# Layer 3's norm, gates and feed-forward in one stage, with later chunks' norm and later thirds' gates between the products

### What is the reference?

```python
x = x + _L3_ffn_ref((_layernorm(x, axis=-1))[None], ...)[0]

def _L3_ffn_ref(x, ...):            # cut to its sense
    g = softmax(x @ gW + gb)        # 4 experts, the best 2 kept and weighed again by a softmax
    s = relu(relu(x @ sW1 + sb1) @ sW2 + sb2) @ sW3 + sb3
    h = relu(einsum('baf,efh->ebah', x, eW1) + eb1)     # 256 -> 128
    h = relu(einsum('ebah,ehg->ebag', h, eW2) + eb2)    # 128 -> 64
    o = einsum('ebag,ego->ebao', h, eW3) + eb3          # 64 -> 256
    return s + sum over experts of weight * o
```

### What was edited?

The classes LN (this use), Gates and FFN3 are replaced by one class, Tail. It takes the norm of chunks 0 and 1 and the gates of the first third (two chunks, 904 rows, in eight tiles of 113 rows) first, and then goes through the six chunks of the feed-forward part, written out without a hardware loop. Between the products of chunks 0 and 2 stand the norms of chunks 2, 3 and 4, 5; between those of chunks 1 and 3 the gates of the second and third third. The product tiles go round four PSUM banks where they had six; banks 4 and 5 are for the norm and the gates, 6 and 7 for the last products. The wait for the split weights stands behind the first third's gates. The arithmetic is the same.

```diff
-        class Gates:
...
-        class LN:
...
-        class FFN3:
...
+        class Tail:
+            GT = CW // 4
+            GR = 8
             a = BIG[:, W3N:W3N + 9 * CW].rearrange("p (t n) -> p t n", t=9)
             hi = BIG[:, W3N + 9 * CW:W3N + 9 * CW + 9 * CW // 2].bitcast(F16).rearrange("p (t n) -> p t n", t=9)
             lo = BIG[:, W3N + 9 * CW + 9 * CW // 2:W3N + 18 * CW].bitcast(F16).rearrange("p (t n) -> p t n", t=9)
             hwx = BIG[:, W3N + 18 * CW:W3N + 20 * CW].rearrange("p (t n) -> p t n", t=2)
             wh = BIG[:, 0:W3N // 2].bitcast(F16)
             wl = BIG[:, W3N // 2:W3N].bitcast(F16)
...
+            E = E3
+            def __init__(self, before, weights):
+                self.ln = Stage("seq", mean=CH, d=CH, sq=CH, var=CH, sd=2 * CH, rs=CH, nt=2 * CH, y=CH, hi=CH, lo=CH)
+                self.gate = Stage("seq", lg=3, cw=3, fm=3, a=12, tr=CH, rh=CH, rl=CH)
+                self.st = Stage("last", bc=CH, hm=9 * CH, ha=9 * CH, hw=2 * CH, hi=9 * CH, lo=9 * CH, yd=CH, ev=CH)
+                self.before, self.weights = before, weights
+                self.done = [self.st.end("ev")]
+            @staticmethod
+            def spots(c):
+                return (0, 1) if c == 1 else (4, 5)
+            def small(self, i):
+                return R2[0:self.GT, 12 * CW + 32 * i:12 * CW + 32 * i + 32].rearrange("p (t e) -> p t e", e=self.E)
             def bias(self, i):
                 name, o = (("sb1", i) if i < 2 else ("eb1", i - 2) if i < 6 else ("sb2", 0) if i == 6
...
             def pe(self, pe):
                 after(pe, *self.before)
...
+                n, g, s, wh, wl = self.ln, self.gate, self.st, self.wh, self.wl
+                def mean(c):
+                    if c > 1:
+                        n.wait(pe, "d", c)
+                        g.wait(pe, "rl", c // 2 * 2)
+                    for f in range(FT):
+                        mm = pe.matmul(ps[:, self.spots(c)[0], 0:CW], meanf, xT[:, f, chunk(c)], start=f == 0, stop=f == FT - 1)
+                    mm.then_inc(n["mean"], 1)
+                def var(c):
+                    n.wait(pe, "sq", c + 1)
+                    if c > 1:
+                        n.wait(pe, "nt", 2 * c - 1)
+                    for f in range(FT):
+                        mm = pe.matmul(ps[:, self.spots(c)[1], 0:CW], meanf, ln_sq[:, c % 2, f, :], start=f == 0, stop=f == FT - 1)
+                    mm.then_inc(n["var"], 1)
+                def logits(x):
+                    n.wait(pe, "lo", 2 * x + 2)
+                    a, w = _ROWS["gb"]
+                    for t in range(self.GR):
+                        out = ps[0:self.GT, 4, t * self.E:(t + 1) * self.E]
+                        cs = slice(x * THIRD + t * self.GT, x * THIRD + (t + 1) * self.GT)
+                        for f in range(FT):
+                            ws = slice(2 * D + f * self.E, 2 * D + (f + 1) * self.E)
+                            mm3(pe, out, XH[:, f, cs], XL[:, f, cs], WH[:, ws], WLo[:, ws], start=f == 0)
+                        pe.matmul(out, ones16[:, 0:self.GT], rowh[:, a:a + w], start=False, stop=False)
+                        mm = pe.matmul(out, ones16[:, 0:self.GT], rowl[:, a:a + w], start=False, stop=True)
+                    mm.then_inc(g["lg"], 1)
+                def turn(x):
+                    g.wait(pe, "fm", x + 1)
+                    n.wait(pe, "nt", 4 * x + 3)
+                    for b in range(2):
+                        for j in range(4):
+                            mm = pe.transpose(ps[0:self.E, 5 - b, j * self.GT:(j + 1) * self.GT], self.small(4)[:, 4 * b + j, :],
+                                              ident[0:self.GT, 0:self.GT])
+                        mm.then_inc(g["tr"], 1)
+                def tile(c, i, terms):
+                    if 9 * c + i >= 4:
+                        s.wait(pe, "ha", 9 * c + i - 3)
+                    out = ps[:, i % 4, 0:CW]
+                    for k, (at, (bh, bl)) in enumerate(terms):
+                        mm = mm3(pe, out, wh[:, at:at + P], wl[:, at:at + P], bh, bl, start=k == 0, stop=k == len(terms) - 1)
+                    mm.then_inc(s["hm"], 1)
+                for z in (mean, var):
+                    for c in range(2):
+                        z(c)
+                logits(0)
+                turn(0)
+                after(pe, self.weights)
+                for c in range(CH):
                     X = [(XH[:, f, chunk(c)], XL[:, f, chunk(c)]) for f in range(FT)]
                     H = [(self.hi[:, t, :], self.lo[:, t, :]) for t in range(9)]
...
+                    ahead = c % 2 == 0 and c + 2 < CH
+                    gates = (c + 1) // 2 if c % 2 and c + 1 < CH else None
+                    if c == 0:
+                        n.wait(pe, "nt", 3)
                     for i in range(2):
...
+                        if c and i == 0:
+                            s.wait(pe, "lo", 9 * c)
+                            s.wait(pe, "hw", 2 * c)
+                        tile(c, i, [(W3["sW1"] + f * D + i * P, X[f]) for f in range(FT)])
+                    if ahead:
+                        mean(c + 2)
                     for e in range(4):
...
+                        tile(c, 2 + e, [(W3["eW1"] + f * 512 + e * P, X[f]) for f in range(FT)])
+                    if ahead:
+                        var(c + 2)
+                        mean(c + 3)
+                    if gates:
+                        logits(gates)
+                    s.wait(pe, "lo", c * 9 + 2)
+                    tile(c, 6, [(W3["sW2"] + f * P, H[f]) for f in range(FT)])
                     for p in range(2):
...
+                        s.wait(pe, "lo", c * 9 + 4 + 2 * p)
+                        tile(c, 7 + p, [(W3["eW2"] + e * P, H[2 + e]) for e in (2 * p, 2 * p + 1)])
+                    g.wait(pe, "rl", c // 2 * 2 + 2)
+                    s.wait(pe, "ha", c * 9 + 8)
                     for p in range(2):
                         for i, cw in enumerate((cwh, cwl)):
...
+                            mm = pe.matmul(ps[:, (1, 2)[p], 0:CW], sel2[:, p * P:(p + 1) * P], cw[:, chunk(c)],
                                            start=i == 0, stop=i == 1)
                     mm.then_inc(s["bc"], 1)
...
+                    s.wait(pe, "ev", c)
                     for f in range(FT):
                         out, fs = ps[:, 6 + f, 0:CW], slice(f * P, (f + 1) * P)
...
+                        mm3(pe, out, b2h[:, 3, fs], b2l[:, 3, fs], cwh[:, chunk(c)], cwl[:, chunk(c)], start=True)
                         a = _ROWS["sb3"][0] + f * P
                         pe.matmul(out, rowh[:, a:a + P], ones16[:, 0:CW], start=False, stop=False)
                         pe.matmul(out, rowl[:, a:a + P], ones16[:, 0:CW], start=False, stop=False)
...
+                    if ahead:
+                        var(c + 3)
+                    s.wait(pe, "lo", c * 9 + 9)
                     for f in range(FT):
...
+                        for k, (at, h) in enumerate([(W3["sW3"] + f * P, 6)] + [(W3["eW3"] + p * D + f * P, 7 + p) for p in range(2)]):
+                            mm = mm3(pe, ps[:, 6 + f, 0:CW], wh[:, at:at + P], wl[:, at:at + P], H[h][0], H[h][1], stop=k == 2)
                     mm.then_inc(s["yd"], 1)
+                    if gates:
+                        turn(gates)
             def act(self, act):
+                act.preload_act_table_set("natural_log_exp_and_others")
                 after(act, *self.before)
...
+                n, g, s = self.ln, self.gate, self.st
+                def square(c):
+                    u = c % 2
+                    n.wait(act, "d", c + 1)
+                    act.activation(ln_sq[:, u, :, :], ln_d[:, u, :, :], ACT.Square).then_inc(n["sq"], 1)
+                def root(c):
+                    u = c % 2
+                    n.wait(act, "var", c + 1)
+                    act.activation(ln_sd[:, u, :], ps[:, self.spots(c)[1], 0:CW], ACT.Ln, bias=eps[:, 0:1]).then_inc(n["sd"], 1)
+                    n.wait(act, "sd", 2 * c + 1)
+                    act.activation(ln_sd[:, u, :], ln_sd[:, u, :], ACT.Exp, scale=-0.5).then_inc(n["sd"], 1)
+                    n.wait(act, "sd", 2 * c + 2)
+                    act.activation(ln_r2[:, u, :], ln_sd[:, u, :], ACT.Square).then_inc(n["rs"], 1)
+                def high(c):
+                    n.wait(act, "y", c + 1)
+                    act.activation(XH[:, :, chunk(c)], ln_d[:, c % 2, :, :], ACT.Copy).then_inc(n["hi"], 1)
+                def powers(x, first):
+                    k = 4 * x + (0 if first else 2)
+                    g.wait(act, "a", k + 1)
+                    z = self.small(1) if first else sm[0:self.GT, 3, 0:self.GR, :]
+                    act.activation(z, z, ACT.Exp).then_inc(g["a"], 1)
+                def gate_high(x):
+                    for c in (2 * x, 2 * x + 1):
+                        g.wait(act, "tr", c + 1)
```

(176 more changed lines are left out.)

152 lines of the change are left out of this document (2 added, 150 removed).

### What does the profiler show before the change?

One profiled execution on the slowest core, in us unless ns is written; L12 is line 12 of the kernel. 1 busy time (PEld: TensorE's weight loads), 2 busy tenths in 40 slices (PEclk: granted clock), 3 DMA queues, 4 the chain that ended last, 5 costly groups with the idle time before them and its releaser, 6 DMA issues. The chain is left out here.

```text
span 2603.4 us, 47137 instructions
## 1 busy us (share of the span) xinstructions
PE 2077.9 (80%) x17062; PEld 1393.7 (54%) x17062; DVE 1553.8 (60%) x2982; ACT 1073.9 (41%) x2336; POOL 456.2 (18%) x432
## 2 busy tenths in 40 slices
PE   6899285999999988559966899388944999997497
PEld 3777153788888877436643677266632222222243
DVE  6665755554444555544447887533365999996633
ACT  6454274411111233236645776155542223233354
POOL 0000553000000022035531234144400000000200
PEclk9999597999999999779988899699956999998699
DMA  4998367255464688436524673422132232221001
GB/s 137 326 355 271 98 149 240 95 210 236 192 253 182 270 304 303 171 116 191 169 86 116 171 186 88 174 64 67 58 101 86 86 114 79 86 79 45 16 0 43
DMA packets 231685, 391.27 MB, mean 150 GB/s; under 512 B 19960, under 2 KB 183417, under 8 KB 214714
## 3 DMA queue, kind: packets, MB, share of 16 engines
q1 hardware_dynamic: 208830, 343.95, 39.2%
q0 software_dynamic: 13152, 35.93, 5.1%
q10 hardware_dynamic: 9504, 8.65, 1.0%
HBM read 308.59 MB, written 79.89 MB: 149 GB/s over the span
## 5 line engine op out<-in xcount | busy, mean ns | idle before, releaser
L949 PE MATMUL ps<-R,BIG 128*128 128x256 f16 (+1 forms) x1936 | 538.1, 278 | 23.1 <-DVE BIG L1435 13.4
L950 PE MATMUL ps<-R,BIG 128*128 128x256 f16 x1936 | 534.4, 276 | 0.0
L951 PE MATMUL ps<-R,BIG 128*128 128x256 f16 (+1 forms) x1936 | 534.4, 276 | 0.0
L1914 DVE TENSOR_TENSOR X<-X 128x512 f16<-128x512 f32 (+1 forms) x152 | 84.5, 557 | 319.4 <-ACT X L1893 308.0
L2382 PE MATMUL ps<-BIG 128*64 128x452 f32 x1056 | 234.6, 566 | 35.3 <-DVE BIG L2497 30.9
L949 PEld LDWEIGHTS ps<-R,BIG 128*128 128x128 f16 x1936 | 189.9, 98 | 60.4 <-DVE BIG L1435 13.7
L261 PE MATMUL ps<-X,BIG 128*128 128x128 f16 x904 | 193.6, 228 | 22.8 <-issue 14.8
L950 PEld LDWEIGHTS ps<-R,BIG 128*128 128x128 f16 x1936 | 192.3, 99 | 25.3
L951 PEld LDWEIGHTS ps<-R,BIG 128*128 128x128 f16 x1936 | 190.1, 98 | 28.2
L263 PE MATMUL ps<-X,BIG 128*128 128x128 f16 x904 | 194.5, 228 | 7.8 <-issue 7.5
L262 PE MATMUL ps<-X,BIG 128*128 128x128 f16 x904 | 189.4, 223 | 9.3 <-issue 9.1
(11 more groups left out here) (351 smaller groups left out, 4509.1 us busy)
## 6 DMA issues: line engine op xcount, KB each, us to landing
BIG<-adj_split SPq DMA_DIRECT2D x66, 1408.0 KB, 10.8
BIG<-in_adjT SPq DMA_DIRECT2D x42, 1408.0 KB, 11.1
adj_split<-BIG SPq DMA_DIRECT2D x22, 1408.0 KB
BIG<-in_adj SPq DMA_DIRECT2D x22, 1408.0 KB, 6.1
BIG<-in_adjT SPq DMA_DIRECT2D x66, 452.0 KB, 3.3
XX<-in_f SPq DMA_DIRECT2D x64, 256.0 KB, 4.0
experts_split<-XX SPq DMA_DIRECT2D x64, 256.0 KB
BIG<-experts_split SPq DMA_DIRECT2D x16, 1024.0 KB, 12.5
```

Source lines behind the costliest of these rows:

```text
L949: pe.matmul(out[:, 0:n], pr[:, 0, k, :], h[:, k, 0:n], start=start, stop=False)
L950: pe.matmul(out[:, 0:D], pr[:, 0, k, :], l[:, k, 0:D], start=False, stop=False)
L951: return pe.matmul(out[:, 0:n], pr[:, 1, k, :], h[:, k, 0:n], start=False, stop=stop)
```

### How fast was the old version?

| what | value |
|---|---|
| median of 3 runs | 2606.19 us (2605.15 to 2611.28) |
| the profiled execution's own time | 2605.24 us |
| its span in the profile | 2603.4 us |
| TensorE busy | 2077.9 us (80%) |
| VectorE busy | 1553.8 us (60%) |
| ScalarE busy | 1073.9 us (41%) |
| granted TensorE clock, mean | 0.905 |
| granted clock, 2420 to 2450 us | 0.68 |
| granted clock, 2490 to 2530 us | 0.93 |

### What was expected?

TensorE mostly waits for VectorE and ScalarE in 76.0 us ahead of the first product; the chunks are nearly all its own work. 2606.2 - 47.4 + 21 = about 2579, predicted 2578 us, 8 in 10 between 2564 and 2592.

### Did it help?

The edit hardly moved the run time (+0.46%).

The changed kernel takes 2618.86 us (median of 8 runs, 2617.25 to 2622.36) against 2606.34 us of the kernel before (8 runs, 2604.17 to 2611.28) in the same comparison: ratio 1.0046, 95% interval 1.0035 to 1.0057. It is slower, by 12.5 us; 2578 us was forecast. The profiled execution has a span of 2617.0 us (2603.4 before).

The account below looks back on a forecast made before the run.

Parts of the forecast that it names:

- gain ahead of the first product: Between the norm's start and the first feed-forward product: that product starts near 2425 and not 2472.4, 47 us gone.
- What the chunks give back: In the feed-forward chunks: norm, logits and transposes moved between the products, with their waits, give back 21 us.
- Eight logit tiles ahead of the first product take 3 us: Ahead of the first product: eight logit tiles 3 us, gate chain 6 to 8 us, a transpose; ready near 2424 us.
- Two chunks' norm: Ahead of the first product: only two chunks' norm is left, estimated at 16 us from the timeline's steps.
- the wait for them: Ahead of the first product: split weights set the same point, GpSimd ending its last block at 2424.9 us.
- Chunks with gates take 24.5 us: Two chunks with gates between their products: 24.5 us each, as two thirds' logits and transposes add 4 us each.
- Chunks 0 and 2 take 27 us: Chunks 0 and 2: 27 us each, with the next chunks' norm added and its steps holding back relu 7.
- TensorE's own part: Four chunks' norm on TensorE between products: up to 4.7 us a chunk at the old mixed clock, about 3.5 at full.
- The last two chunks are as before: Last two feed-forward chunks: unchanged, where each chunk took 20.5 us before.
- The rival: Unhidden norm and gate waits, lower clock: every chunk loses another 5.5 us, 2612 us; no own chance, slower overall 0.02.

### Why was the prediction wrong?

The forecast was 2578 us, 28 us faster; measured were 2618.9 us, 12.5 us slower. Its gain ahead of the first product was nearly right (47 us forecast, 40.8 measured). What the chunks give back was put at 21 us and is 54 us: this is where the forecast failed.

The main cause of the measured outcome is the serial work that now stands between the products. In chunks 0 and 2 the steps of the norm hold back relu 7 (ScalarE's relu on the eighth of nine product tiles), and the spreading of the gate weights waits for it. In chunks 1 and 3 the logits wait for the norm's end, VectorE's gates for the logits, and relu 7 for the gates. With the norm of chunks 2 to 5 left out, the stretch from the norm's first matmul to the last eviction fell from 210.2 us by 37.4 to 172.8 us; the forecast had put that norm at 13 us, and TensorE's own matmuls are 12 of the 37.4. With only the later logits made independent of the norm, it fell by 17.1 us.

The second cause is the width of the logit tiles, 113 columns and not 128. With seven of eight tiles loaded 128 wide and nothing else changed, the stretch fell by 13.5 us to 196.6, where the kernel before has 197.0, and the whole kernel came out level with it (ratio 0.9994, 0.9965 to 1.0022; the changed kernel had 1.0046). Either cause alone would do for the 13.1 us by which the stretch is longer than before; the two overlap, and their parts don't add up.

Step by step, as the prediction put it:

- *Eight logit tiles ahead of the first product take 3 us, and it starts near 2425 us.* The price was taken from tiles 128 wide (0.39 us a tile at a granted clock of 0.50); the new ones took 0.95 us, 7.7 us for eight. Two chunks' norm, put at 16 us, took 19.3 us to the first logit. The first product started at 2431.6, with the split weights ready at 2424.9, so the wait for them, put level with the gates, wasn't the later one. The trace of the changed kernel gives the weight loads of a logit 194 to 219 ns each, that of the kernel before 103 to 109 ns. The Trainium skill, page "TensorE: Matmul & The Clock Gate", section "Weight-path perf modes — Fast Weight Load (FWL) and DoubleRow", says that the fast way to load weights is used when there are 128 of them and the type isn't FP32. The traces agree: in one run and at one clock, a tile of eight short matmuls took 0.39 us at 128 wide and 0.95 us at 113. The gates' tile of 113 stood in the description of the change and was read only as a shorter one.
- *Chunks with gates take 24.5 us, 4 us above before.* This is the step that failed most: they took 35.9 and 35.3, 22 us more for the two. The sum had 4 us for logits and transposes, and no wait. Measured: 7.6 us of logits, 5.4 us in which TensorE idles ahead of them for the norm of the chunk after next, and a granted clock at its lower level (0.50) through the logits and into the tiles behind them. So the spreading started 25.8 us behind the chunk's beginning and not 10.0 as before, and from there to the end both kernels take 10.1 to 10.2 us. With logits that need no new columns, these chunks took 27.0 and 28.7 us and the logits 4.9 us. With both mended they took 29.5 us: VectorE took up the logits no earlier, TensorE waited longer behind them, and the granted clock behind that wait was 0.60.
- *Chunks 0 and 2 take 27 us.* They took 32.6 (from the first product to the next chunk's) and 30.1. The mechanism was right: relu 7 sits behind square, centring, scale and root of the norm, and TensorE waited 3.0 us for it in each. Two terms were too small. TensorE's own part, put at 3.5 us a chunk at full clock, was read from the variance's matmuls alone; with those of the mean it is four groups of 1.5 us, 6 us. And nothing was put on what follows the wait: in chunk 0 the biases, a variance (3.4 us and not 1.7) and the first six of the 18 last products ran at the lower level. Leaving out the later norm took 10.7 and 9.1 us from these chunks, where the sum had 6.5 for each.
- *The last two chunks are as before.* They took 21.0 and 20.2 us, near the 20.5 us of the sum; in the kernel before these two took 20.2 and 18.5.
- *The rival: waits that aren't hidden and a clock that falls in every chunk, 2612 us.* It named the waits, and got almost no chance. That its time is near is in part luck: it put 5.5 us, without saying from what, on top of the sum in every chunk, while measured were 5.6, 11.4, 3.1 and 10.8 us on top in the first four and nothing to speak of in the last two. The kernel before already had the pattern in five of its six chunks: a wait of 1.6 us ahead of the last products, and nine matmuls at half rate behind it (the last chunk kept the full clock). Its trace in the first chunk:

```profile
2488.85 0.55 PE L261 MATMUL ps<-BIG 128*128 128x452 f16 x1 [1.59 <-DVE BIG L2627]
2489.19 0.58 PE L262 MATMUL ps<-BIG 128*128 128x452 f16 x1
...
2492.45 0.36 PE L262 MATMUL ps<-BIG 128*128 128x452 f16 x1
```

Idle TensorE as such doesn't set the length of the chunks with gates. With the later logits moved behind the ninth tile the work filled part of the 5.4 us ahead of them, the idle time came back further on (8.4 us a chunk in all and not 7.0), and the two chunks became longer, 37.2 and 38.4 us. No run took the idle time away and left the chain as it was.

Of the 5.7 us that wider tiles gave ahead of the first eviction, only 1.5 are an earlier first product: the logits were 3.9 us shorter, but began 0.5 us later, and the gates' chain on VectorE took 8.3 us and not 6.4 beside GpSimd's splitting of the weights. The other 4.2 us lie in chunk 0, 3.4 of them behind the spreading, where the granted clock was 0.84 and not 0.61.

Open: it wasn't settled what makes the clock fall in one chunk with gates and not in the other, when the later logits read ready columns: at chunk 1's end it was granted in full, at chunk 3's at 0.83 of full, for the same instructions and the same waits of 1.7 us ahead of the last products. Nor was it tried to let the spreading wait for relu 6: it writes banks 1 and 2, which relus 5 and 6 empty, so that by the code relu 7 is one more than the banks need. In chunk 0 relu 6 ended 4.5 us ahead of relu 7. VectorE needs relu 7 all the same for its next product, so less than the wait of 3.0 us may be won.

### What carries over to other kernels?

When serial work is put between products of engines that work in order, write down its chain through all engines and compare it with the chunk, not only its busy time with the free time: 12 us of matmuls cost 37.4 us here. Price each new instruction from rows of its own shape. A tile size that divides the work evenly is no gain here if it leaves the full width of 128 stationary columns: with 4 moving columns the load is the price, and it doubled; load 128 and ignore the surplus. An added wait can also cost what runs behind it at the lower clock, as behind most waits in these traces, though not behind all.

### What did the runs show that was not expected?

- Fifteen columns fewer made the load of f16 weights take 218 ns and not 104 to 110, in the same run and at the same granted clock (0.50). At a granted clock of 1.00 the eight 113-wide tiles took 4.9 us (without the later norm, 2441.88 to 2446.75), so the lower level cost another 2.8 us in each third. Seven wide tiles and a narrow one took 3.8 us at 0.50 and 3.2 at 1.00.
- With the wide tiles the gates' chain began while GpSimd still split weights. VectorE's operations on 113x32 numbers, 0.19 us alone, took up to 1.03 us there, and three of them ended within 0.1 us of a GpSimd subtraction. Half of the 3.9 us that the faster logits gave there went back into that.
- Two runs in which the gate weights were spread 18.5 us behind the chunk's start differ by 2.4 us at its end: TensorE had idled 1.85 us ahead of the spreading in one (granted clock 1.00 behind it) and 3.36 us in the other (0.60). Less work ahead of a wait went with a longer chunk.
- The stretch is steady where the whole isn't: chunk 4 took 20.7 to 21.0 us and chunk 5 20.2 us in all six kernels with the new stage, while the start of the stretch moved by 28 us between executions.
